# Moving the first batch's layer norm rows to ScalarE, and reordering three short pieces of work in a fused attention and FFN kernel

## The chip, the cores and the metric

The kernel runs on one core of one Trainium2 chip. Its engines are TensorE (PE in the rows, its weight loads PEld), VectorE (DVE), ScalarE (ACT) and GpSimd (POOL); SyncE (SP) only issues DMAs. The metric is the time of one execution on the device, in microseconds (us). Three executions of the kernel before took 380.25, 382.51 and 382.8 us. A fourth, the profiled one, took 379.53 us, of which 377.7 us lie between its first and its last instruction (the span).

## What is computed

```python
def reference(x, Wqkv, bqkv, Wo, bo, gate_t, up_t, down_t, gate_s, up_s, down_s):   # x: [4, 512, 512]
    xn = layernorm(x)                                   # over the last axis, no gain, no shift
    q, k, v = split(xn @ Wqkv + bqkv)                   # one head, 128 wide
    out = softmax(q @ k.T / sqrt(128)) @ v
    s = out @ Wo + bo
    gate = xn @ (gate_t * gate_s[:, None]).T            # gate_t, up_t: [1792, 512], entries -1, 0, 1
    up = xn @ (up_t * up_s[:, None]).T
    y = (silu(gate) * up) @ (down_t * down_s[:, None]).T
    return x + s * silu(y)
```

All inputs are float32 or int32. The kernel multiplies in float16 and keeps the precision by splitting each float32 operand in a high part (its float16 cast) and a low part (what the cast leaves), so that most products are done twice or three times. Layer norm's `rsqrt` is a bit trick followed by Newton steps on VectorE.

## The kernel before

The four batches of 512 rows are worked off one after the other. For batch `b`, TensorE runs fourteen "chunks" of 128 hidden columns (`gate_chunk(b, c)`: 8 matmuls for the gate, 8 for the up product, each 128x512), and at the end `down_group(b)`. Between the chunks stand the pieces of attention: `project_qk`, `scores`, `project_v`, `probs_times_v`, `project_o`. The order of the work on each engine is written out by hand, engine by engine; every engine runs its own list in order, and semaphores join them. A wait therefore holds everything that stands behind it on its engine.

One chunk passes through four engines: TensorE fills the gate bank, ScalarE takes the tanh (L447), VectorE multiplies twice (L714, L720, which writes `hidden`), ScalarE casts it to `hid_hi` (L452), GpSimd subtracts to get `hid_lo` (L344). The banks are doubled: TensorE may begin the gate of chunk `c` when VectorE has read that of chunk `c - 2`.

The first batch has no earlier batch to hide its layer norm behind. Its four tiles of 128 rows are loaded by SyncE; VectorE makes mean and `rstd` of each tile by a chain of ten small steps; the rows are normalised in place by GpSimd for tiles 0 and 1 (L349) and by VectorE for tiles 2 and 3 (L653); TensorE transposes each tile through a matmul with the identity (L939), ScalarE copies the transposed halves to `xn_hi` (L387), VectorE subtracts to get `xn_lo` (L666), and `first_chunk` begins (L1066). Matmuls on a matrix of ones (L1075, counts in `WARM_UP`) fill TensorE's time until then: `WARM_UP[0]` at the very start, `WARM_UP[1 + t]` ahead of the transposes of tile `t`, `WARM_UP[5]` ahead of the first chunk. GpSimd also issues the loads of the gate and up weights (L317, `load_gate_up(k)`: two loads of 256 KB for chunks `2k` and `2k + 1`) and of the down weights (L320).

Queries, keys and values of a batch are read from PSUM by ScalarE into float32 (L393, L398, L403), cast by VectorE (L671, `take_qkv_hi`), and their low part is subtracted by GpSimd (L334, `take_qkv_lo`). `scores(0)` waits for the low parts of queries and keys, `probs_times_v(0)` (L1003) for that of the values. In the same stretch the second batch is normalised: statistics (L577, L583), ten Newton steps (`layernorm_newton(1)`, L605 to L614), the rows themselves (`layernorm_apply(1)`, L660), their float16 cast on ScalarE (L412, `take_rows_hi`) and the low part on GpSimd (L328, `take_rows_lo`), from where SyncE transposes them by DMA. After `probs_times_v(0)` ScalarE reads the result (L434), VectorE splits it (`split_o`, L702 and L704), and `project_o(0)` needs both halves (L1020, L1023).

Of the kernel before, what the change touches and what calls it, by code (L numbers as in the profile page):

```python
# [5 lines left out]
ALU = mybir.AluOpType  # L6
# [18 lines left out]
def gated_attention_ffn(nc, x, wqkv, bqkv, wo, bo, gate_t, up_t, down_t, gate_s, up_s, down_s, out):  # L25
# [8 lines left out]
    HT = TT // 2  # L34
    WARM_UP = (14, 8, 3, 3, 2, 3)
    LN_STEPS = 13
# [13 lines left out]
    with ExitStack() as ctx:  # L50
# [50 lines left out]
        mean = mean_var[:, :, 0]  # L101
        var_eps = sb("var_eps", [P, TT], F32)
        rs_y = sb("rs_y", [P, 3, TT], F32)
        rs_scaled = sb("rs_scaled", [P, TT], F32)
# [76 lines left out]
        ln_step = sem("ln_step")  # L181
        first_ln_step = [sem(f"first_ln_step{t}") for t in range(TT)]
        first_xn_made = [sem(f"first_xn_made{t}") for t in range(TT)]
        xn_made = sem("xn_made")
# [122 lines left out]
        def _(pool):  # L307
# [14 lines left out]

            def take_rows_lo(b):
                for t in range(TT):
                    pool.wait_ge(xrows_hi_made, (b - 1) * TT + (t + 1))
                    if b >= 2:
                        pool.wait_ge(xlo_turned[t], (b - 1) * 16)
                    nc.gpsimd.tensor_tensor(xn_rows_lo[:, t, :], x_sb(b)[:, t, :], xn_rows_hi[:, t, :],  # L328
                                            ALU.subtract).then_inc(xrows_lo_made, 1)
# [16 lines left out]

            def first_apply(t):
                pool.wait_ge(first_ln_step[t], FIRST_LN_STEPS)
                nc.gpsimd.tensor_scalar(x_sb(0)[:, t, :], x_sb(0)[:, t, :], mean[:, t:t + 1], rstd[:, t:t + 1],  # L349
                                        ALU.subtract, ALU.mult).then_inc(first_xn_made[t], 1)  # L350

            pool.wait_ge(x_loaded[0][1], 16)
            load_gate_up(0)
            first_apply(0)
            first_apply(1)
            load_gate_up(1)
            load_gate_up(2)
            for b in range(B):
                for c in range(FC):
                    take_hidden_lo(b, c)  # L360
                    if b == 0 and c < 4:
                        load_gate_up(c + 3)
                    if b == 0 and c == 3:
                        take_qkv_lo(0, range(0, 2))
                    if b == 0 and c == 6:
                        take_rows_lo(1)
                    if b == 0 and c == 7:
                        take_qkv_lo(0, range(2, 3))
                    if b == 0 and 6 <= c < 6 + B:
                        load_down(c - 6)  # L370
                    if c == (10 if b == 0 else 6):
                        if b == 0:
                            pool.wait_ge(rows_loaded, 32)
                        add_bo(b)
                    if c == (11 if b == 0 else 7) and b + 1 < B:
                        take_qkv_lo(b + 1, range(0, 2))
                    if c == (12 if b == 0 else 8) and b + 1 < B:
                        take_qkv_lo(b + 1, range(2, 3))
                if b + 2 < B:
                    take_rows_lo(b + 2)  # L380

        @block.scalar
        def _(act):
            def take_first_xn_hi(h):
                act.wait_ge(xt_full, h + 1)
                for g in range(2):
                    nc.scalar.activation(first_part(xn_hi, h, g), xt_bank(h, g), ACT.Copy).then_inc(xhi_made, 1)  # L387
# [79 lines left out]
            def square_wqkv(n):  # L467
# [5 lines left out]
            nc.scalar.activation(qkv_hi[:, 1, 0:FC], gu_scale[:], ACT.Square,  # L473
                                 accum_out=square_parts[:, 2:3]).then_inc(gu_square_made, 1)
            take_first_xn_hi(0)
            take_first_xn_hi(1)
# [96 lines left out]
        def _(dve):  # L573
# [64 lines left out]
            def first_newton(t, k):  # L638
# [7 lines left out]
                else:  # L646
                    new = rstd[:, col] if n == 2 else rs_y[:, n + 1, col]
                    nc.vector.scalar_tensor_tensor(out=new, in0=rs_u[:, n, col], scalar=(3.0, 12.0, 768.0)[n], in1=y,
                                                   op0=ALU.add, op1=ALU.mult).then_inc(first_ln_step[t], 1)

            def first_apply(t):
                dve.wait_ge(first_ln_step[t], FIRST_LN_STEPS)
# [128 lines left out]
            first_negate(2)  # L781
            first_variance(3)
            first_guess(2)
            first_negate(3)
            first_newton(2, 0)
            first_guess(3)
            for k in range(1, 6):
                first_newton(2, k)
                first_newton(3, k - 1)
            nc.vector.tensor_scalar(tanh_scale[:], gate_s_sb[:], 0.5 / XN_SCALE, None,  # L790
                                    ALU.mult).then_inc(scales_made, 1)
            first_newton(3, 5)
            first_apply(2)
            first_apply(3)
            dve.wait_ge(gu_norm_full, 1)
# [36 lines left out]
            layernorm_variance(1)  # L832
            layernorm_newton(1)
            take_qkv_hi(0, 0)
            take_qkv_hi(0, 1)
            gate_chunk(0, 4)
            dve.wait_ge(norm_step, NORM_STEPS + 2)
# [21 lines left out]
            take_probs_lo(0, 3)  # L859
            layernorm_apply(1)  # L860
            gate_chunk(0, 7)
            take_qkv_hi(0, 2)
            gate_chunk(0, 8)
            layernorm_stats(2)
# [304 lines left out]
```

## Time and profile before

| | us |
|---|---|
| executions | 380.25, 382.51, 382.8 |
| the profiled execution | 379.53 |
| its span | 377.7 |
| TensorE busy | 366.7 (97%) |
| VectorE busy | 217.9 (58%) |
| ScalarE busy | 136.7 (36%) |
| GpSimd busy | 123.8 (33%) |

Busy time is the time in which an engine ran an instruction; the records of matmuls overlap, so that two matmuls that follow one another at once start 0.216 us apart although each is shown with 0.38 us. The first number of a row of a timeline is the start in us from the first instruction, the second the time from there to the end of the row's last instruction. A bracket gives the idle time of the engine just before the row and what ended it.

### The profile page before, as it was taken

What the parts mean: (1) busy time and instruction counts of PE and PEld (TensorE: products, weight loads), DVE (VectorE), ACT (ScalarE), POOL (GpSimd) and SP (SyncE); (2) the same over time, 40 slices, a digit from 0 to 9 for tenths busy, and PEclk for the clock granted to TensorE, in tenths of its full rate; (3) what the DMA queues carried; (4) which work ended last, traced back from release to release, by engine and by line L of the source; (5) the groups of instructions that cost most, each with busy time, mean ns of one, the idle gap of its engine ahead of it and who ended that gap; (6) DMA issues with size and microseconds to landing.
All of it is one profiled execution on the core that took longest, in us unless ns stands there. A gap on an engine that the chain in (4) does not pass through costs nothing.

```text
span 377.7 us, 5411 instructions
## 1 busy us (share of the span) xinstructions
PE 366.7 (97%) x2090; PEld 190.6 (50%) x2090; DVE 217.9 (58%) x453; ACT 136.7 (36%) x239; POOL 123.8 (33%) x115
## 2 busy tenths in 40 slices
PE   8899896999999999999999999999999999999996
PEld 8544362446456444464447444464447544444445
DVE  6669787564757655358647755334346755543336
ACT  1373564423312744333402653333211464334101
POOL 3655337643600234432700132542300114333100
PEclk9999999999999999999999999999999999999999
DMA  7999444990014445000011544000001451000011
GB/s 166 326 296 162 56 97 94 134 94 3 14 44 136 93 106 156 13 0 3 0 56 51 148 98 97 2 0 3 0 28 57 139 85 28 0 2 0 1 57 56
DMA packets 54586, 27.37 MB, mean 72 GB/s; under 512 B 39329, under 2 KB 48545, under 8 KB 54561
## 3 DMA queue, kind: packets, MB, share of 16 engines
q1 hardware_dynamic: 39504, 21.51, 21.4%
q0 software_dynamic: 14624, 5.51, 13.6%
q8 instruction: 16, 0.26, 0.3%
q14 instruction: 10, 0.07, 0.1%
q10 hardware_dynamic: 432, 0.02, 0.1%
HBM read 20.99 MB, written 4.19 MB: 67 GB/s over the span
## 4 chain that ended last, share of the span: by engine, by line
PE 86%; DVE 7%; POOL 3%; ACT 2%; issue 1%; DMA 1%; SPq 0%; DVEq 0%
PE psum L933 49%; PE psum L1055 26%; PE psum L950 3%; PE psum L955 1%; POOL x_both L349 1%; DVE hidden L720 1%; PE psum L1003 1%; POOL qkv_lo L334 1%; PE psum L1023 1%; PE psum L1020 1%; PE psum L1004 1%; PE psum L1021 1%; PE psum L1009 1%; DMA x_both<-in_x 1%; DVE x_both L660 1%
## 5 line engine op out<-in xcount | busy, mean ns | idle before, releaser
L344 POOL TENSOR_TENSOR hid_lo<-hidden,hid_hi 128x512 f16<-128x512 f32 x56 | 65.2, 1164 | 207.4 <-ACT hid_hi L452 207.3
L1055 PE MATMUL psum<-down_w,hid_hi 128*128 128x512 f16 (+2 forms) x336 | 88.8, 308 | 0.0
L1055 PE MATMUL psum<-down_w,hid_lo 128*128 128x512 f16 (+2 forms) x336 | 88.4, 308 | 0.0
L933 PE MATMUL psum<-xn_hi,up_w 128*128 128x512 f16 x220 | 83.4, 379 | 0.0
L933 PE MATMUL psum<-xn_lo,up_w 128*128 128x512 f16 x220 | 83.4, 379 | 0.0
L933 PE MATMUL psum<-xn_lo,gate_w 128*128 128x512 f16 x220 | 83.4, 379 | 0.0
L933 PE MATMUL psum<-xn_hi,gate_w 128*128 128x512 f16 x220 | 83.4, 379 | 0.0
L452 ACT ACTIVATE hid_hi<-hidden 128x512 f16<-128x512 f32 x56 | 35.2, 629 | 96.8 <-DVE hidden L720 96.8
L714 DVE SCALAR_TENSOR_TENSOR gate_act<-gate_act,psum 128x512 f32<-128x512 f32 x56 | 38.4, 685 | 54.4 <-ACT gate_act L447 54.3
L720 DVE SCALAR_TENSOR_TENSOR hidden<-gate_act,hid_scale,psum 128x512 f32<-128x512 f32 x56 | 41.9, 748 | 12.2 <-PE psum L933 11.1
L447 ACT ACTIVATE gate_act<-psum,tanh_scale 128x512 f32<-128x512 f32 x56 | 38.1, 680 | 27.0 <-PE psum L933 25.3
L1055 PEld LDWEIGHTS psum<-down_w,hid_lo 128*128 128x128 f16 x336 | 32.9, 98 | 20.9
L1055 PEld LDWEIGHTS psum<-down_w,hid_hi 128*128 128x128 f16 x336 | 32.9, 98 | 20.9
L457 ACT ACTIVATE probs<-probs 128x512 f32<-128x512 f32 (+2 forms) x24 | 11.7, 488 | 74.8 <-DVE probs L729 74.8
L933 PEld LDWEIGHTS psum<-xn_lo,up_w 128*128 128x128 f16 x220 | 21.5, 98 | 26.0
L933 PEld LDWEIGHTS psum<-xn_hi,up_w 128*128 128x128 f16 x220 | 21.5, 98 | 26.0
L933 PEld LDWEIGHTS psum<-xn_hi,gate_w 128*128 128x128 f16 x220 | 21.6, 98 | 25.3 <-DVE gate_act L714 0.7
L933 PEld LDWEIGHTS psum<-xn_lo,gate_w 128*128 128x128 f16 x220 | 21.5, 98 | 24.7
L729 DVE TENSOR_TENSOR probs<-psum,half_down_s 128x512 f32<-128x512 f32 (+2 forms) x24 | 12.3, 512 | 37.4 <-PE psum L1055 36.9
L671 DVE CAST qkv_hi<-wqkv_sb 128x512 f16<-128x512 f32 x12 | 7.0, 588 | 21.0 <-ACT wqkv_sb L393 11.1
L334 POOL TENSOR_TENSOR qkv_lo<-wqkv_sb,qkv_hi 128x512 f16<-128x512 f32 x12 | 14.1, 1177 | 11.7 <-DVE qkv_hi L671 11.7
L696 DVE SCALAR_TENSOR_TENSOR probs_lo<-probs,probs_scale,probs_hi 128x512 f16<-128x512 f32 x16 | 12.3, 771 | 7.1 <-DVE probs_scale L688 4.1
(127 smaller groups left out, 405.9 us busy)
## 6 DMA issues: line engine op xcount, KB each, us to landing
x_both<-in_x SPq DMA_DIRECT2D x16, 256.0 KB, 4.9
x_out<-in_x SPq DMA_DIRECT2D x16, 256.0 KB, 3.7
out<-x_out SPq DMA_DIRECT2D x12, 256.0 KB, 2.0
gate_w<-in_gate_t POOLq DMA_DIRECT2D x7, 256.0 KB, 6.6
up_w<-in_up_t POOLq DMA_DIRECT2D x7, 256.0 KB, 8.3
down_w<-in_down_t POOLq DMA_DIRECT2D x4, 448.0 KB, 10.3
wqkv_sb<-in_wqkv SPq DMA_DIRECT2D x2, 384.0 KB, 5.8
out<-x_out SPq DMA_DIRECT2D x4, 128.0 KB, 1.7
```

Of the source, the lines that this page charges most:

```text
L334: nc.gpsimd.tensor_tensor(qkv_lo[:, n, :], qkv_f32[:, n, :], qkv_hi[:, n, :], ALU.subtract).then_inc(qkv_lo_made, 1)
L344: nc.gpsimd.tensor_tensor(hid_lo[:, c, :], hidden[:, c % 2, :], hid_hi[:, c, :], ALU.subtract).then_inc(lo_made, 1)
L447: nc.scalar.activation(gate_act[:, c % 2, :], gate_bank(c), ACT.Tanh, scale=tanh_scale[:, c:c + 1]).then_inc(gtanh_made, 1)
L452: nc.scalar.activation(hid_hi[:, c, :], hidden[:, c % 2, :], ACT.Copy).then_inc(hi_made, 1)
L457: nc.scalar.activation(y_tanh[:, n % 2, lo:hi], half_y[:, n % 2, lo:hi], ACT.Tanh).then_inc(ytanh_made, 1)
L696: nc.vector.scalar_tensor_tensor(out=probs_lo[:, t, :], in0=probs[:, t, :], scalar=probs_scale[:, t:t + 1], in1=probs_hi[:, t, :], op0=ALU ...
L714: nc.vector.scalar_tensor_tensor(out=gate_act[:, c % 2, :], in0=gate_act[:, c % 2, :], scalar=1.0, in1=gate_bank(c), op0=ALU.add, op1=ALU. ...
L720: nc.vector.scalar_tensor_tensor(out=hidden[:, c % 2, :], in0=gate_act[:, c % 2, :], scalar=hid_scale[:, c:c + 1], in1=up_bank(c), op0=ALU ...
L729: nc.vector.tensor_tensor(half_y[:, n % 2, lo:hi], down_bank(n, lo, hi), half_down_s[:, lo:hi], ALU.mult).then_inc(halfy_made, 1)
L933: last = nc.tensor.matmul(out, stationary, moving, start=(n == 0), stop=(n == len(terms) - 1))
L950: nc.tensor.matmul(bank, w[:, j, cols], xn_hi[:, b % 2, j, :], start=(j == 0 and w is wqkv_hi), stop=False)
L1055: last = nc.tensor.matmul(down_bank(n, lo, hi), half[:, c, bass.ts(t, P)], down_w[:, c, lo:hi], start=(c == 0 and half is hid_hi), stop=(c ...
```

## The change

Four things are done. (1) The rows of tiles 0, 1 and 2 of the first batch are normalised by ScalarE, as `x * rstd + shift`, with `shift = -mean * rstd` from a new small VectorE instruction for each of these tiles; GpSimd normalises none, VectorE only tile 3. GpSimd thus issues its first six weight loads one after the other, and the counts of warm-up matmuls become 12, 9, 1, 2, 1, 3 (28 in all, before 33). (2) VectorE casts queries and keys of the first batch ahead of the second batch's Newton steps, not behind them. (3) VectorE writes the rows of tiles 0 and 1 of the second batch where it wrote all four, and those of tiles 2 and 3 behind chunk 7 and the cast of the values. (4) GpSimd takes the values' low part ahead of the low parts of rows 2 and 3, and each of the four loads of down weights is issued one chunk later.

```diff
-    WARM_UP = (14, 8, 3, 3, 2, 3)
+    WARM_UP = (12, 9, 1, 2, 1, 3)
...
         @block.gpsimd
...
             pool.wait_ge(x_loaded[0][1], 16)
-            load_gate_up(0)
-            first_apply(0)
-            first_apply(1)
-            load_gate_up(1)
-            load_gate_up(2)
+            for k in range(3):
+                load_gate_up(k)
...
                     if b == 0 and c == 6:
-                        take_rows_lo(1)
+                        take_rows_lo(1, range(0, HT))
                     if b == 0 and c == 7:
                         take_qkv_lo(0, range(2, 3))
-                    if b == 0 and 6 <= c < 6 + B:
-                        load_down(c - 6)
+                        take_rows_lo(1, range(HT, TT))
+                    if b == 0 and 7 <= c < 7 + B:
+                        load_down(c - 7)
...
         @block.scalar
+            def first_apply(t):
+                act.wait_ge(first_shift_made[t], 1)
+                nc.scalar.activation(x_sb(0)[:, t, :], x_sb(0)[:, t, :], ACT.Identity, bias=shift[:, t:t + 1],
+                                     scale=rstd[:, t:t + 1]).then_inc(first_xn_made[t], 1)
...
+            for t in range(TT - 1):
+                first_apply(t)
             take_first_xn_hi(0)
             take_first_xn_hi(1)
...
         @block.vector
+            def first_shift(t):
+                dve.wait_ge(first_ln_step[t], FIRST_LN_STEPS)
+                nc.vector.scalar_tensor_tensor(out=shift[:, t:t + 1], in0=mean[:, t:t + 1], scalar=-1.0,
+                                               in1=rstd[:, t:t + 1], op0=ALU.mult,
+                                               op1=ALU.mult).then_inc(first_shift_made[t], 1)
...
             first_variance(3)
+            first_shift(0)
+            first_shift(1)
...
                 first_newton(3, k - 1)
+            first_shift(2)
...
             first_newton(3, 5)
-            first_apply(2)
-            first_apply(3)
+            first_apply(TT - 1)
...
             layernorm_variance(1)
-            layernorm_newton(1)
             take_qkv_hi(0, 0)
             take_qkv_hi(0, 1)
+            layernorm_newton(1)
             gate_chunk(0, 4)
...
-            layernorm_apply(1)
+            layernorm_apply(1, range(0, HT))
             gate_chunk(0, 7)
             take_qkv_hi(0, 2)
+            layernorm_apply(1, range(HT, TT))
             gate_chunk(0, 8)
             layernorm_stats(2)
```

On VectorE, between the variance of the second batch and chunk 4 of the first, there stands before (an order listing; `rs_t`, `rs_u`, `rs_y` and `rstd` belong to the Newton steps, the CAST makes the high parts of queries and keys, `gate_act` is the beginning of chunk 4):

```order
L597 TENSOR_SCALAR rs_y<-var_eps 128x4
L606 TENSOR_TENSOR rs_t<-rs_y 128x4
L609 SCALAR_TENSOR_TENSOR rs_u<-rs_t,var_eps 128x4
L614 SCALAR_TENSOR_TENSOR rs_y<-rs_u,rs_y 128x4
L606 TENSOR_TENSOR rs_t<-rs_y 128x4
L609 SCALAR_TENSOR_TENSOR rs_u<-rs_t,var_eps 128x4
L614 SCALAR_TENSOR_TENSOR rs_y<-rs_u,rs_y 128x4
L605 TENSOR_SCALAR rs_scaled<-rs_y 128x4
L606 TENSOR_TENSOR rs_t<-rs_y 128x4
L609 SCALAR_TENSOR_TENSOR rs_u<-rs_t,var_eps 128x4
L614 SCALAR_TENSOR_TENSOR rstd<-rs_u,rs_scaled 128x4
L671 CAST qkv_hi<-wqkv_sb 128x512 x2
```

The two casts now stand ahead of all ten Newton steps, right behind the bit trick that starts them:

```order
L599 TENSOR_SCALAR rs_y<-var_eps 128x4
L679 CAST qkv_hi<-wqkv_sb 128x512 x2
L608 TENSOR_TENSOR rs_t<-rs_y 128x4
L611 SCALAR_TENSOR_TENSOR rs_u<-rs_t,var_eps 128x4
L616 SCALAR_TENSOR_TENSOR rs_y<-rs_u,rs_y 128x4
L608 TENSOR_TENSOR rs_t<-rs_y 128x4
```

On GpSimd, around chunk 7 of the first batch, there stands before (`xn_rows_lo` are the low parts of the second batch's rows, `qkv_lo` that of the values, `down_w` the loads of down weights):

```order
L344 TENSOR_TENSOR hid_lo<-hidden,hid_hi 128x512 x3
L328 TENSOR_TENSOR xn_rows_lo<-x_both,xn_rows_hi 128x512 x4
L320 DMA down_w<-in_down_t 128x14x128
L344 TENSOR_TENSOR hid_lo<-hidden,hid_hi 128x512
L334 TENSOR_TENSOR qkv_lo<-wqkv_sb,qkv_hi 128x512
L320 DMA down_w<-in_down_t 128x14x128
```

and now:

```order
L346 TENSOR_TENSOR hid_lo<-hidden,hid_hi 128x512 x3
L330 TENSOR_TENSOR xn_rows_lo<-x_both,xn_rows_hi 128x512 x2
L346 TENSOR_TENSOR hid_lo<-hidden,hid_hi 128x512
L336 TENSOR_TENSOR qkv_lo<-wqkv_sb,qkv_hi 128x512
L330 TENSOR_TENSOR xn_rows_lo<-x_both,xn_rows_hi 128x512 x2
L322 DMA down_w<-in_down_t 128x14x128
```

Two of the four subtractions and the load no longer stand ahead of the values' low part; they stand behind it.

## Rows read from the trace of the kernel before

**Rows 1.** The page, busy time of each engine.

```profile
PE 366.7 (97%) x2090; PEld 190.6 (50%) x2090; DVE 217.9 (58%) x453; ACT 136.7 (36%) x239; POOL 123.8 (33%) x115
```

**Rows 2.** Waits of TensorE, 10 to 100 us: total, times, longest.

```profile
PE psum L1003 <- POOL qkv_lo L334: 2.9, 1, 2.9
PE psum L939 <- POOL x_both L349: 2.3, 2, 1.5
PE psum L933 <- POOL qkv_lo L334: 1.1, 1, 1.1
```

**Rows 3.** Timeline of TensorE: start, length, what (idle before it).

```profile
15.96 1.02 PE L1066 MATMUL psum<-xn_hi,gate_w 128*128 128x512 f16 x4
...
40.27 0.39 PE L933 MATMUL psum<-qkv_hi 128*128 128x512 f16 x1 [1.12 <-POOL qkv_lo L334]
...
65.86 0.39 PE L1003 MATMUL psum<-pt_sb,qkv_hi 128*128 128x512 f16 x1 [2.88 <-POOL qkv_lo L334]
```

**Rows 4.** The chain that ended last: start, length, engine, line.

```profile
68.62 3.45 PE psum L933 x16
72.07 0.22 PE psum L1020
```

**Rows 5.** Timeline, the first batch's rows and their transposes.

```profile
8.35 4.13 POOL L349 TENSOR_SCALAR x_both<-x_both,mean_var,rstd 128x512 f32<-128x512 f32 x2 [1.99 <-DVE rstd L648]
...
10.06 0.16 DVE L648 SCALAR_TENSOR_TENSOR rstd<-rs_u,rs_y 128x1 f32<-128x1 f32 x1
...
10.52 1.39 DVE L653 TENSOR_SCALAR x_both<-x_both,mean_var,rstd 128x512 f32<-128x512 f32 x2
...
15.21 1.08 ACT L387 ACTIVATE xn_hi<-psum 128x512 f16<-128x512 f32 x2 [0.91 <-PE psum L939]
```

**Rows 6.** Timeline of ScalarE, 128x512 with pointers for both bias and scale.

```profile
42.17 0.78 ACT L418 ACTIVATE probs<-psum,neg_max,score_scale 128x512 f32<-128x512 f32 x1 [1.51 <-DVE neg_max L679]
```

**Rows 7.** DMA: GpSimd's queue, 18.7 to 27.7 us; then the load issued at 13.24.

```profile
q0 software_dynamic: 1256, 0.62, 50.4%
...
up_w<-in_up_t POOLq DMA_DIRECT2D x1, 256.0 KB, 8.4
```

**Rows 8.** Timeline around the casts of queries and keys.

```profile
34.77 1.17 POOL L344 TENSOR_TENSOR hid_lo<-hidden,hid_hi 128x512 f16<-128x512 f32 x1 [2.34 <-ACT hid_hi L452]
...
34.96 1.01 DVE L609 SCALAR_TENSOR_TENSOR rs_u<-rs_t,var_eps 128x4 f32<-128x4 f32 x1
...
35.73 0.69 ACT L398 ACTIVATE wqkv_sb<-psum,bias 128x512 f32<-128x512 f32 x1
...
36.40 0.16 DVE L609 SCALAR_TENSOR_TENSOR rs_u<-rs_t,var_eps 128x4 f32<-128x4 f32 x1
...
36.68 0.75 POOL L317 DMA_DIRECT2D up_w<-in_up_t  x1
...
37.84 2.38 POOL L334 TENSOR_TENSOR qkv_lo<-wqkv_sb,qkv_hi 128x512 f16<-128x512 f32 x2 [0.41 <-DVE qkv_hi L671]
```

**Rows 9.** Timeline, the second batch's rows and chunk 8's tanh.

```profile
54.28 2.75 DVE L660 TENSOR_SCALAR x_both<-x_both,mean_var,rstd 128x512 f32<-128x512 f32 x4
...
60.50 0.68 ACT L447 ACTIVATE gate_act<-psum,tanh_scale 128x512 f32<-128x512 f32 x1
```

**Rows 10.** Line L660, durations of one in ns: least, median, most.

```profile
L660 DVE TENSOR_SCALAR x_both<-x_both,mean_var,rstd x4: 532/534/1376, 54.3 to 55.7; 128x512 f32<-128x512 f32 x4
```

**Rows 11.** Timeline, chunk 9 on ScalarE and the split of attention's output.

```profile
66.47 0.63 ACT L452 ACTIVATE hid_hi<-hidden 128x512 f16<-128x512 f32 x1 [2.55 <-DVE hidden L720]
...
69.38 1.21 DVE L702 CAST oT_hi<-wo_sb 128x512 f16<-128x512 f32 x1 [2.94 <-ACT wo_sb L434]
70.62 0.69 DVE L704 TENSOR_TENSOR oT_lo<-wo_sb,oT_hi 128x512 f16<-128x512 f32 x1
```

**Rows 12.** Timeline, the first two groups of warm-up matmuls (two records each).

```profile
1.14 5.78 PE L1075 MATMUL psum<-ones 128*128 128x128 f32 x28 [1.14 <-POOL ones L309]
...
6.90 2.03 PE L1075 MATMUL psum<-ones 128*128 128x128 f32 x16
```

More of the change, by code:

```diff
@@ L102, in gated_attention_ffn @@
         var_eps = sb("var_eps", [P, TT], F32)
+        shift = sb("shift", [P, TT], F32)
         rs_y = sb("rs_y", [P, 3, TT], F32)
@@ L182, in gated_attention_ffn @@
         first_ln_step = [sem(f"first_ln_step{t}") for t in range(TT)]
+        first_shift_made = [sem(f"first_shift_made{t}") for t in range(TT - 1)]
         first_xn_made = [sem(f"first_xn_made{t}") for t in range(TT)]
@@ L321, in load_down, with take_rows_lo @@
                                down_t[q].rearrange("p (c h) -> p c h", c=FC)).then_inc(down_loaded, 16)
-            def take_rows_lo(b):
-                for t in range(TT):
+            def take_rows_lo(b, tiles=range(TT)):
+                for t in tiles:
                     pool.wait_ge(xrows_hi_made, (b - 1) * TT + (t + 1))
@@ L345, in take_hidden_lo @@
                                         ALU.subtract).then_inc(lo_made, 1)
[L347 to L350, printed above, removed]
             pool.wait_ge(x_loaded[0][1], 16)
-            load_gate_up(0)
-            first_apply(0)
-            first_apply(1)
-            load_gate_up(1)
-            load_gate_up(2)
+            for k in range(3):
+                load_gate_up(k)
             for b in range(B):
```

## The prediction

> **What bounds the kernel.** The page's first part says that TensorE is busy for 97% of the span [rows 1], so a gain can only come from the little time in which it is idle or does nothing useful. The waits of TensorE say where that is: behind the first 10 us there are three, and none after 66 us [rows 2]. The timeline gives their place. The first chunk begins at 15.96; what TensorE did until then was warm-up, transposes and waiting. The scores begin at 40.27 behind a wait for GpSimd's low part of the keys, and `probs_times_v` at 65.86 behind a wait for that of the values [rows 3]. Sixteen matmuls that follow one another take 3.45 us, 0.216 each [rows 4], while a record shows 0.38; so each idle time of rows 3 is 0.16 too short, and the two waits cost 1.28 and 3.04 us. The most that the change could take from them is 4.32 us, beside what the start gives. All later matmuls follow one another up to the last few us, so what TensorE gains by 72 us comes out at the end.
>
> **Part 1, the start.** GpSimd takes 4.13 us for two tiles, and it is the wait for these rows that TensorE shows [rows 2, 5]. The new way, step by step: `rstd` of tiles 0 and 1 is ready when GpSimd starts, 8.35; the two shifts add 0.25 (a small VectorE step has 0.16, and the two overlap) [rows 5]. ScalarE starts at 8.6. One operation of 128x512 with pointers for scale and bias takes 0.78, with a pointer for the bias alone 0.69 [rows 6, 8]; back to back they follow a bit closer, and I take 0.65: tiles 0 and 1 are done at 9.9. Tile 2's `rstd` ends at 10.22 [rows 5], with its shift 10.45, so ScalarE has tile 2 done at 11.15, and VectorE tile 3 at about 11.5 (two tiles took it 1.39, it now writes one [rows 5]). TensorE transposes tile 2 at 11.2, does one warm-up and transposes tile 3 until 12.35 (by 2.03 us for 16 records [rows 12] I estimate 0.45 to 0.5 for the four records of a tile, and 0.25 for a warm-up). ScalarE's copy of the second half then starts at 12.4, where it started at 15.21 before; the first chunk came 0.75 behind that start [rows 3, 5], now at 13.2. **Gain 2.75.** Bounds: with 0.58 or 0.85 for each ScalarE operation 2.95 or 2.5; I keep 2.4 to 3.1. The counts of warm-ups cost nothing, since three of them (0.75) end before the second half is copied.
>
> What this could run into is weights. Chunk 2 stands behind the 32 matmuls of two chunks and some small ones, for which I put 0.5: at 15.96 + 6.9 + 0.5 = 23.4 before, and at 20.6 now. The later of its two loads was issued at 13.24 and landed 8.4 later, at 21.6 [rows 7]. Both are now issued some 6 us earlier. Even if they didn't begin before 12.48, when GpSimd had its rows done [rows 5]: beside SyncE's loads its queue moved 1256 packets in 9 us [rows 7], two loads of 256 KB in packets of 512 bytes are 1024, hence 7.3 us, and they land at 19.8. That is 0.8 ahead of the need. If it lands at 21.6 all the same, TensorE stands 1.0 us at chunk 2, but only it: the scores wait for GpSimd (part 2), so of this 1.0 about 0.1 is left at 40 us. I cost it at nothing.
>
> From here on I count in the times of before, as if part 1 were not there, and add its 2.75 at the end.
>
> **Part 2, queries and keys.** ScalarE has the keys at 35.73 + 0.69 = 36.42 [rows 8]; the casts are now done at 36.9, where the Newton steps held them until 38. But GpSimd, which needs them, issues chunk 6's weights until 36.68 + 0.75 = 37.43. The two subtractions (2.39) then start at 37.47 and not at 37.84 [rows 8], the scores at 39.9: **gain 0.37** of 1.28. The other end is 1.28, if the low parts came at once.
>
> The Newton steps now lie beside these two subtractions. One of them, beside `hid_lo` of 34.77 to 35.94, took 1.01 us and ended at 35.97, with the subtraction; the same step alone took 0.16 [rows 8]. So a step that starts beside a GpSimd subtraction ends with it. Three of ten steps come before 37.47, one between the subtractions, the rest after 39.85: the chain ends at 40.9, chunk 4 leaves VectorE at 42.4, the row maxima start 1.25 later than before (relative to TensorE 1.6). TensorE doesn't wait for that, as it runs two chunks ahead; softmax has idle time that takes up most of it, and I let **0.4** of it through to the second batch's rows. The Trainium skill (GPSIMD Engine Reference, Key points) has GpSimd share its SBUF interfaces with VectorE, with contention for VectorE's 2-port modes and for instructions with two SBUF inputs. It gives no time; the trace gives 1.01 against 0.16. By it the 0.4 is there; without it the chain would end at 38.9 and the 0.4 would be nothing.
>
> **Part 3, the values.** Before, VectorE wrote four tiles of rows from 54.28 to 57.03 [rows 9]; the longest took 1.38 and was the last, the others 0.53 [rows 10]. With two, chunk 7 starts 1.75 earlier, less the 0.4: `hidden` at 57.05. ScalarE casts it (0.63) and reads the values: 58.25. VectorE's cast 0.45 more, GpSimd is done with chunk 7's `hid_lo` at 59.6 and with the values' low part at 60.8. TensorE needs it at 65.86 - 3.04 - 0.37 = 62.45 [rows 3]: **the wait goes altogether, 3.04**, with 1.6 to spare. Even two holds of 0.7 leave it gone.
>
> What is late next is `project_o`. Chunk 8's tanh now stands on ScalarE behind the rows of tiles 2 and 3, and these on VectorE behind the cast of the values. From `hidden` of chunk 7: 0.6 + 0.55 (ScalarE) + 0.5 (cast) + 0.95 (two tiles) + 0.6 (ScalarE's cast of tile 3) = 3.2, so tanh at 60.3 where it was at 60.50 [rows 9]. That is with no hold. The cast and the two tiles fall beside chunk 7's `hid_lo` and the values' low part, 1.16 each: all held, it is 1.7 later. I take half, 0.9 later than before, since the held one of rows 10 was one of four. Behind the tanh come chunk 8, the third batch's statistics and chunk 9, all on VectorE without a pause; then ScalarE's cast for chunk 9, done at 67.1 before [rows 11], now at 68.0. Only behind this does ScalarE read attention's output: 68.7. The cast `oT_hi` took 1.21 beside a `hid_lo` [rows 11], as it again would: 69.65; `oT_lo` 0.69 more: 70.35. TensorE would like to start `project_o` at 72.07 - 3.41 = 68.66 [rows 4] and `oT_lo` 0.43 later. It starts at 69.7 and waits once more for 0.25: **a new wait of 1.25**. Ends: none (everything unheld), and 2.4 (everything held, some of it twice).
>
> The down loads are issued one chunk later, behind work whose last wait is far ahead of `down_group`; attention's sums of `bo` likewise. The second batch's DMA transposes move by less than 1 us against TensorE. I cost these at nothing; their cover is the two chunks of 3.45 us between `project_o` and the next projections' last part.
>
> **Sum.** 2.75 + 0.37 + 3.04 - 1.25 = **4.9 us**. The profiled execution took 379.53, so 374.6 for its like. But it was quicker than all three timed ones (median 382.51): the median less 4.9 is 377.6, the mean of all four, 381.3, less 4.9 is 376.4. I predict 377.0.
>
> **The rivals.** (a) *No new wait*: VectorE's large operations miss GpSimd's, as three of four did in rows 10. Then 2.75 + 3.41 = 6.15, time 375.8. For it: tile rows in 0.53. Against: VectorE and GpSimd now work at the same things at the same time, and `oT_hi` was held already. Chance 0.22. (b) *The new wait eats more*: 2.4, so a gain of 3.75, or less if weights cost some too; time 378.3. Chance 0.18. (c) *The start gives little*: ScalarE or the third tile's chain is later than I think, or the weights of chunk 1 aren't there, so that the first chunk comes 1.5 earlier only: gain 3.65 or less, 378.5. Against: each duration is in a row. Chance 0.08. (d) *Slower*: TensorE's clock. The first 14 warm-ups took 5.78 us, the next eight 2.03 [rows 12], so each took 0.41 and then 0.25: it starts at the lower of its levels (1.2 GHz) and has risen to the higher (2.4) behind this unbroken work. The change takes away two of the 14, and five of 33 in all. If TensorE fell back and did the first chunks at the lower level, each 0.216 would be 0.43; it decides at 4.9 us of work (23 matmuls), and for 1% slower than before it takes 40, the first chunk and one and a half more: some 386. Against: the pause ahead of tile 0's transposes was 1.5 (the warm-ups end at 8.93, half of GpSimd's 4.13 us at 10.4 [rows 5, 12]) and the pace held; now tile 0 is there at 9.3, and the warm-ups end at about 8.7. The Trainium skill (TensorE: Matmul & The Clock Gate, Part 1) says that the warm-up is a matter of time, not of a number of matmuls; by it two fewer change nothing, and the trace can't tell, as it has one rise only. Chance 0.04.
>
> **How the numbers follow.** The forecast has 0.48. A measurement of this kernel tells about 1%, 3.8 us, from no change. The forecast lies 1.1 above that, (a) clearly, (b) and (c) around it: faster by over 1% 0.66, within 1% 0.30, slower 0.04. The range goes from (a) with the quicker of the executions, 373.8, to a gain of 2.4 against the median, 380.2.
>
> **What would show it.** L1066 starts at 13.2 and not at 15.96; tiles 0 and 1 on ScalarE at 8.6. The scores start 3.1 earlier than 40.27 and still wait for GpSimd. Some Newton step behind the casts takes about 1 us. No wait at L1003; one at L1020 or L1023 for `oT_hi` and `oT_lo`, 1.25 in all, and no other behind it. I am wrong if TensorE waits at chunk 2 and that isn't given back at the scores, if the new wait is gone or above 2.4, or if a wait shows behind 75 us.

## The result, and the profile after

Four executions of the changed kernel took 375.27, 375.38, 375.57 and 377.04 us (median 375.48); four of the kernel before 380.25 to 382.8 (median 382.44). The ratio estimated from all of them is 0.985, 95% interval 0.981 to 0.989; that of the two medians is 0.982, and it flatters the change, since the kernel before has a median of 380.8 in the 57 executions of it that were timed beside the experiments (e1). The forecast was 377.0, with faster by over 1% as the likeliest outcome.

The profiled execution took 375.57 us. Its page begins:

```profile
span 373.7 us, 5394 instructions
...
PE 365.6 (98%) x2080; PEld 189.2 (51%) x2080; DVE 221.8 (59%) x455; ACT 138.6 (37%) x242; POOL 119.5 (32%) x113
```

So between the two profiled executions the span fell by 4.0 us, while the medians are 7.0 apart. The 4.0 are read from the traces first; what the timed executions gain beyond them takes most of the experiments.

The waits of TensorE from 7 us on, which answer to [rows 2]:

```profile
PE psum L1031 <- DVE oT_hi L710: 1.7, 1, 1.7
PE psum L950 <- ACT x_both L381: 0.9, 1, 0.9
PE psum L944 <- POOL qkv_lo L336: 0.8, 1, 0.8
```

The wait for the values' low part is gone. One for `oT_hi`, at the output projection, is new. In the timeline of TensorE (start, length, idle before), which answers to [rows 3, 4]:

```profile
13.29 1.02 PE L1077 MATMUL psum<-xn_hi,gate_w 128*128 128x512 f16 x4
...
37.24 0.39 PE L944 MATMUL psum<-qkv_hi 128*128 128x512 f16 x1 [0.75 <-POOL qkv_lo L336]
...
67.72 0.38 PE L1031 MATMUL psum<-wo_hi,oT_hi 128*128 128x512 f16 x1 [1.74 <-DVE oT_hi L710]
67.94 0.38 PE L1032 MATMUL psum<-wo_lo,oT_hi 128*128 128x512 f16 x1
68.36 0.39 PE L1034 MATMUL psum<-wo_hi,oT_lo 128*128 128x512 f16 x1
```

The first chunk came at 15.96 and comes at 13.29, 2.67 earlier; the scores came at 40.27 and come at 37.24, 3.03 earlier. For the output projection the same view of the kernel before has

```profile
71.91 0.38 PE L1020 MATMUL psum<-wo_hi,oT_hi 128*128 128x512 f16 x1
```

(the 72.07 of [rows 4] is from the view of the chain, which puts this matmul 0.16 later). It came at 71.91 and comes at 67.72, 4.19 earlier, and loses 0.20 again where `oT_lo` is late (0.42 between two starts, for 0.22). From there to the end the trace lists no wait of TensorE, and the 3.99 arrive as 4.0 at the end.

How VectorE and GpSimd get there, in the stretch of the values, which answers to [rows 9 to 11] (timelines of VectorE, ScalarE and GpSimd, put together by time):

```profile
55.70 1.16 POOL L346 TENSOR_TENSOR hid_lo<-hidden,hid_hi 128x512 f16<-128x512 f32 x1
55.75 1.40 DVE L679 CAST qkv_hi<-wqkv_sb 128x512 f16<-128x512 f32 x1 [1.18 <-ACT wqkv_sb L403]
57.07 1.83 DVE L668 TENSOR_SCALAR x_both<-x_both,mean_var,rstd 128x512 f32<-128x512 f32 x2
57.22 1.39 POOL L336 TENSOR_TENSOR qkv_lo<-wqkv_sb,qkv_hi 128x512 f16<-128x512 f32 x1 [0.36 <-DVE qkv_hi L679]
59.47 0.67 ACT L447 ACTIVATE gate_act<-psum,tanh_scale 128x512 f32<-128x512 f32 x1
...
65.97 0.67 ACT L434 ACTIVATE wo_sb<-psum,bias 128x512 f32<-128x512 f32 x1
66.67 0.91 DVE L710 CAST oT_hi<-wo_sb 128x512 f16<-128x512 f32 x1 [1.27 <-ACT wo_sb L434]
67.61 0.69 DVE L712 TENSOR_TENSOR oT_lo<-wo_sb,oT_hi 128x512 f16<-128x512 f32 x1
```

In the kernel before the cast of the values met nothing on GpSimd:

```profile
59.59 0.43 DVE L671 CAST qkv_hi<-wqkv_sb 128x512 f16<-128x512 f32 x1 [1.18 <-ACT wqkv_sb L403]
```

Now it takes 1.40: it begins beside chunk 7's `hid_lo` and ends 0.29 behind it. The two tiles of rows take 1.83 for about 1.0: the second begins beside the values' low part and ends 0.29 behind it, and that subtraction in turn takes 1.39 for 1.16. So chunk 8's tanh starts at 59.47.

### The profile page after: what moved, and what is told of

It reads as the page before. It is cut to its first block, busy times and chain, and to the rows that moved or that the text cites. A ratio compares the mean times of both kernels' runs of the same rounds, so it can differ in the third digit from the quotient of the medians.

```text
span 373.7 us, 5394 instructions
## 1 busy us (share of the span) xinstructions
PE 365.6 (98%) x2080; PEld 189.2 (51%) x2080; DVE 221.8 (59%) x455; ACT 138.6 (37%) x242; POOL 119.5 (32%) x113
## 3 DMA queue, kind: packets, MB, share of 16 engines
HBM read 20.99 MB, written 4.19 MB: 67 GB/s over the span
## 4 chain that ended last, share of the span: by engine, by line
PE 87%; DVE 8%; ACT 2%; issue 1%; DMA 1%; SPq 0%; DVEq 0%
PE psum L944 49%; PE psum L1066 26%; PE psum L961 4%; PE psum L966 2%; DVE gate_act L722 1%; PE psum L1034 1%; PE psum L1031 1%; PE psum L1032 1%; DMA x_both<-in_x 1%; DVE hidden L728 1%; DVE x_both L668 1%; DVE qkv_hi L679 1%; PE psum L1015 1%; PE psum L1020 1%; PE psum L1014 1%
## 5 line engine op out<-in xcount | busy, mean ns | idle before, releaser
L944 PEld LDWEIGHTS psum<-xn_hi,gate_w 128*128 128x128 f16 x220 | 21.6, 98 | 25.3 <-DVE gate_act L722 0.7
L679 DVE CAST qkv_hi<-wqkv_sb 128x512 f16<-128x512 f32 x12 | 8.8, 736 | 20.1 <-ACT wqkv_sb L393 10.7
```

The costliest lines, as they stand in the source:

```text
L679: nc.vector.tensor_copy(qkv_hi[:, n, :], qkv_f32[:, n, :]).then_inc(qkv_hi_made, 1)
L944: last = nc.tensor.matmul(out, stationary, moving, start=(n == 0), stop=(n == len(terms) - 1))
```

## The experiments

**e1, the kernel before against itself.** No edit.

> The kernel before, unchanged, timed against itself: what a comparison of this kernel can tell from nothing. Its profiled execution was 3 us quicker than the median of the timed ones (379.53 against 382.4), while the change's agreed with its own (375.57 against 375.48). Theory A (chance of one execution): the spread is spread and the ratio is 1.00 within 0.005. Theory B (clock): in most executions of the kernel before, TensorE's clock rises later than in the profiled one; then the slower of these executions list a mean granted clock below 1.000 (about 0.99, since 3 us lost at half speed are 6 us of 378 at 0.5), and the quick ones 1.000.

Ratio 1.000 (0.996 to 1.003). But the executions are not spread evenly. The 57 of the kernel before that were timed beside the experiments (these 12 are not among them) have a median of 380.8 and fall in four groups by the mean granted clock that is listed with each: 13 at 1.000 with spans of 377.4 to 378.2, 18 at 0.995 with 378.4 to 379.1, 18 at 0.991 with 380.1 to 381.0, 8 at 0.987 with 381.7 to 382.0. The profiled execution of the kernel before, with 377.7, was of the quickest group. This one's was of the slowest, and shows where the clock was low (the columns are the stretch, its length, busy time and number for PE, PEld, DVE, ACT and POOL, the granted clock, DMA share, GB/s):

```profile
8.00:11.00 3.00, 0.89 (x9) 0.77 (x8) 3.00 (x20) 0.00 (x0) 2.90 (x2) 1.00 1.24 259
11.30:18.00 6.70, 6.08 (x30) 5.79 (x29) 2.26 (x8) 1.80 (x4) 3.93 (x5) 0.50 1.08 334
18.20:69.00 50.80, 46.82 (x257) 22.81 (x257) 38.02 (x85) 27.01 (x52) 25.55 (x25) 1.00 0.76 136
69.40:72.70 3.30, 3.30 (x9) 1.18 (x8) 0.00 (x0) 0.39 (x1) 3.28 (x4) 0.50 1.55 143
72.80:380.00 307.20, 305.36 (x1743) 154.91 (x1741) 168.38 (x318) 105.26 (x181) 84.89 (x72) 1.00 0.22 50
```

TensorE was granted 0.50, its lower level of 1.2 GHz, in two stretches: from 11.3, behind 3 us in which it had been busy for 0.89, and from 69.4, just behind the 2.9 us wait for the values. In the second the first six matmuls behind the wait still start 0.22 apart; from the seventh (69.51) on they start 0.43 apart:

```profile
68.99 0.38 PE L1003 MATMUL psum<-pt_sb,qkv_hi 128*128 128x512 f16 x1
69.21 0.50 PE L1004 MATMUL psum<-pt_sb,qkv_lo 128*128 128x512 f16 x1
69.51 0.63 PE L1003 MATMUL psum<-pt_sb,qkv_hi 128*128 128x512 f16 x1
69.94 0.63 PE L1004 MATMUL psum<-pt_sb,qkv_lo 128*128 128x512 f16 x1
```

Theory B, as to the place, is half right: the clock doesn't rise late, it falls again, at the start's pauses and behind the values' wait. From group to group the span grows by 1.1 to 1.8 us. The stretch of 3.3 us behind the values' wait is one such step. That of 6.7 us at the start is two: the first chunk came at 18.23 in this execution, for 15.96. The Trainium skill (TensorE: Matmul & The Clock Gate, Part 1) has the gate set by "how busy the PE has been recently", and says that the hardware looks at this independently of when a kernel starts, so that the same kernel changes over at different points. The trace fits both: idle time stands ahead of each fall, and the same wait of 2.9 us is followed by a fall in this execution and by none in that of [rows 3].

**e2, the start's pauses filled, in the kernel before.**

```diff
-    WARM_UP = (14, 8, 3, 3, 2, 3)
+    WARM_UP = (14, 14, 6, 3, 2, 3)
```

> The kernel before with warm-up counts 14, 14, 6, 3, 2, 3 in place of 14, 8, 3, 3, 2, 3: nine more warm-up matmuls, in TensorE's pauses ahead of the transposes of tiles 0 and 1 (1.5 and 0.7 us). No work is made earlier. Theory B (the pauses delay the rise of the clock): median about 3 us lower than the kernel before, near 379.5, ratio 0.992, all clocks 1.000. Theory A: the same as before, ratio 1.00 within 0.003, or up to 0.3 us slower if the last warm-ups end behind the rows.

Ratio 0.998 (0.996 to 1.001), median 380.86 for 380.83: by the time alone this is theory A. The clocks say more. Three of twelve executions have clock 1.000 and nine 0.995 or 0.996; none has less. So the start's pauses are needed for the groups at 0.991 and 0.987 (26 of the 57), and one fall is left. Its place in this profile:

```profile
15.00:64.00 49.00, 46.70 (x256) 22.86 (x255) 36.39 (x83) 27.78 (x52) 23.27 (x24) 1.00 0.83 158
65.40:68.60 3.20, 2.95 (x7) 1.04 (x8) 0.79 (x2) 0.63 (x1) 3.18 (x4) 0.50 1.74 165
```

It is the one behind the values' wait. The expectations that all clocks would be 1.000 and the median 3 us lower were wrong; they had only the start's pauses in them.

**e3, the first part alone.** The changed kernel with the casts, the rows (on VectorE and on GpSimd) and the down loads where they were.

> The change's first part alone: ScalarE writes the rows of tiles 0 to 2, shifts, warm-up counts 12, 9, 1, 2, 1, 3, weight loads issued at once; casts, rows and down loads as before. In the profile L1077's counterpart starts at 13.3, the waits of 1.28 ahead of the scores and 3.04 ahead of probs times V are back, no wait at the output projection: span 377.7 - 2.7 = 375.0. Theory B adds to this what the clock gives in the timed runs: median gain 2.7 + 3, near 376.7, ratio 0.985. Theory A: gain 2.7, ratio 0.993.

Median 377.97, ratio 0.991 (0.987 to 0.994): theory A's 0.993 lies in the interval, theory B's 0.985 doesn't. B had counted on both falls going, and only those of the start could. One of six executions has clock 1.000 (span 374.8, 2.8 below the mean of the kernel before's own quick group), five 0.995 with 376.1 to 376.4; in the profiled one, one of the five, the fall stands behind the values' wait, from 63.5 us. This profile also shows what the forecast had feared and then set aside. TensorE's timeline:

```profile
21.64 0.39 PE L942 MATMUL psum<-xn_hi,gate_w 128*128 128x512 f16 x1 [1.08 <-DMA up_w<-in_up_t]
```

and the later of the two loads, in the DMA issues of 6.8 to 7.4 us (KB, us to landing):

```profile
up_w<-in_up_t POOLq DMA_DIRECT2D x1, 256.0 KB, 14.8
```

Chunk 2's weights were issued at 6.79 and landed at 21.6. TensorE waited 1.1 us for them, and nothing of it was left at the scores: they started 24.4 us behind the first chunk, as in the kernel before (40.27 - 15.96 = 24.3).

**e4, parts 2 to 4 alone.** The kernel before with the casts ahead of the Newton steps, the rows divided, GpSimd's two exchanges and the down loads one chunk later.

> Parts 2 to 4 alone (casts ahead of the Newton steps, rows 2 and 3 behind the values' cast, values' low part ahead of them on GpSimd, down loads one chunk later), the start as before. Profile: first chunk at 15.96, scores 0.37 earlier, no wait ahead of probs times V, a new wait of 2.1 in all at the output projection: span 377.7 - 1.3 = 376.4. Theory B: the start's pauses are those of before, so the median gains 1.3 only, ratio 0.9965. Theory A: the same 1.3. If the orders had a part in the 3 us that the profile doesn't show, the gain would be 4 and the ratio 0.989.

Median 379.46, ratio 0.995 (0.992 to 0.998): a gain near the 1.3 forecast, and the 0.989 lies outside. In the profile the waits are as said, 1.7 (and 0.2) at the output projection and none at the values, span 376.2 for 376.4 expected. Of twelve executions five have a clock of 0.998 or more (376.1 to 376.7), six 0.995, one 0.991. The profiled execution is of the five, so no trace shows where the other seven fell. With e2 and e3 beside it the likely place is the start, whose pauses are those of before; but the new wait of 1.7 is in this kernel too.

**e5, the long pauses filled, nothing made earlier.** The kernel before with e2's counts and thirteen matmuls of no use in place of the values' wait:

```diff
             def probs_times_v(b):
-                pe.wait_ge(qkv_lo_made, (b + 1) * 3)
                 pe.wait_ge(exp_made, b * TT + 1)
+                if b == 0:
+                    for _ in range(13):
+                        nc.tensor.matmul(O_BANK[:, 0:P], ones[:], ones[:], start=True, stop=True)
+                pe.wait_ge(qkv_lo_made, (b + 1) * 3)
```

> The kernel before, its three pauses filled and none removed: warm-up counts 14, 14, 6, 3, 2, 3 and thirteen more warm-up matmuls (0.24 each, 3.0 in all) ahead of probs times V of the first batch. No work of the kernel is made earlier. Theory B2 (TensorE falls to its lower level behind the start's pauses and behind the wait of 3.04, in some executions and not in others; each time costs 1.3 to 1.6 us): all executions at 377.5 to 377.9 of span and clock 1.000, median near 379.5, spread below 0.6 us; against a kernel before that spreads from 379.2 to 383.6 the ratio is about 0.996. Rival (the falls come from something else, DMA or chance): the same three or four groups of spans as in the kernel before, median about 381, ratio 1.00.

Ten of twelve executions have spans of 377.4 to 377.7 and a clock of 0.999 or 1.000, two 379.8 and 381.1 at 0.996; median 379.43, against 380.54 for the kernel before on the same chip (ratio 0.997, 0.994 to 1.000). Its profile's span is 377.7, that of the kernel before, and the waits left are of 0.5 and less: no work came earlier, yet the median is 1.1 lower. The interval of the ratio just reaches 1.000; the groups are what decides. Ten of twelve executions are in the quickest, where the kernel before on this chip had four of 17. So the falls hang on the idle time. The rival predicted the old groups and fails; the two slow ones stay unexplained.

**e6, the third batch's statistics out of the chain to the output projection.** On VectorE, in the changed kernel:

```diff
             gate_chunk(0, 8)
-            layernorm_stats(2)
             gate_chunk(0, 9)
             split_o(0)
+            layernorm_stats(2)
             layernorm_variance(2)
```

> The changed kernel with the third batch's four statistics (2.4 us of VectorE) behind split_o of the first batch, not ahead of its chunk 9. Theory: the new wait of 2.1 us at the output projection comes from the chain tanh of chunk 8, statistics, chunk 9, cast for chunk 9, reading of O. Without the statistics in it the reading of O moves from 65.97 to about 64.9 and oT_hi to 65.6 to 66.4: the wait falls from 1.90 + 0.2 to between 0.1 and 0.9, span 373.7 - 1.6 = 372.1, range 371.6 to 372.8. Rival: the wait is due to the hold of oT_hi beside chunk 9's hid_lo, then it stays above 1.5.

Span 373.2, outside the forecast range, and 0.3 of what it is lower lies at the start (first chunk at 13.03). The median, 375.25, is that of the changed kernel (375.27 in e10): alone the edit gains nothing. The waits of TensorE:

```profile
PE psum L950 <- ACT x_both L381: 1.1, 1, 1.1
PE psum L944 <- POOL qkv_lo L336: 0.8, 1, 0.8
PE psum L1031 <- DVE oT_hi L710: 0.7, 1, 0.7
PE psum L961 <- ACT attn L442: 0.6, 1, 0.6
```

The wait at L1031 fell from 1.7 to 0.7, so the statistics were in its chain and the rival falls. But most of the gain went into a new wait of 0.6 at the second batch's projections: chunk 10 is now late on VectorE behind the same statistics, and ScalarE's `attn` behind chunk 10's cast. This profile also has the longest hold of all, a Newton step of the third batch that begins beside GpSimd's issue of a down load (73.47) and ends with the `attn` addition behind it (77.10):

```profile
73.57 3.56 DVE L611 SCALAR_TENSOR_TENSOR rs_u<-rs_t,var_eps 128x4 f32<-128x4 f32 x1
```

**e7, part 2 undone.** The changed kernel with `layernorm_newton(1)` ahead of the casts of queries and keys.

> The changed kernel with part 2 undone: the Newton steps stand ahead of the casts of queries and keys again. The scores start at 37.6 and not at 37.23; VectorE's first Newton step is held 1 us and not 2.2, and chunk 4 and the row maxima come about 1 us earlier. Theory (part 2 gives nothing, as the output projection is bound by VectorE's and ScalarE's chain behind it): the output projection starts within 0.4 of 67.72, span 373.7 within 0.4 (perhaps 0.2 to 0.4 lower). Rival (part 2's 0.37 us reach the end): span 374.1.

All six executions took 374.65 to 374.78 (median 374.74, 0.5 below the 375.27 of the changed kernel in e10); the span is 372.9, 0.8 below the changed kernel's, more than the 0.4 allowed. The scores come 0.34 later behind the first chunk (24.29 for 23.95), as forecast, and the output projection 0.6 earlier (its wait is 0.8 and not 1.7). The other 0.2 are the start, which differs by as much between executions. Where it comes from: VectorE in the changed kernel, and the Newton step that is held in this one.

```profile
33.79 1.28 DVE L679 CAST qkv_hi<-wqkv_sb 128x512 f16<-128x512 f32 x1 [0.24 <-ACT wqkv_sb L398]
34.98 2.22 DVE L608 TENSOR_TENSOR rs_t<-rs_y 128x4 f32<-128x4 f32 x1
...
34.74 2.44 POOL L336 TENSOR_TENSOR qkv_lo<-wqkv_sb,qkv_hi 128x512 f16<-128x512 f32 x2
```

```profile
32.04 1.01 DVE L611 SCALAR_TENSOR_TENSOR rs_u<-rs_t,var_eps 128x4 f32<-128x4 f32 x1
```

One step on four numbers a lane takes 2.22 us, until both of GpSimd's subtractions are done; ahead of the casts the longest hold is 1.01. The cast of the keys ahead of it took 1.28, begun beside GpSimd's issues of chunk 6's weights (the second from 33.99 to 34.75) and ended 0.3 behind them; the cast of the queries, beside the first issue, took 0.54. Which instruction is caught differs between executions. In e10's, of the same changed kernel, it was the cast of the keys, past the issue and the first subtraction, so that GpSimd could begin the second only at 36.14:

```profile
33.86 2.20 DVE L679 CAST qkv_hi<-wqkv_sb 128x512 f16<-128x512 f32 x1 [0.35 <-ACT wqkv_sb L398]
35.98 0.15 DVE L608 TENSOR_TENSOR rs_t<-rs_y 128x4 f32<-128x4 f32 x1
36.16 1.15 DVE L611 SCALAR_TENSOR_TENSOR rs_u<-rs_t,var_eps 128x4 f32<-128x4 f32 x1
```

There the scores started 24.20 behind the first chunk, so part 2 gave 0.1 and not 0.36. Part 2 by itself costs more than it gives. The rival (0.37 reach the end) is refuted.

**e8, a better order.** The changed kernel with e6's edit and four more:

```diff
-    WARM_UP = (12, 9, 1, 2, 1, 3)
+    WARM_UP = (12, 12, 1, 2, 1, 3)
...                                  # GpSimd
                     take_hidden_lo(b, c)
+                    if b == 0 and c == 3:
+                        take_qkv_lo(0, range(0, 2))
                     if b == 0 and c < 4:
                         load_gate_up(c + 3)
-                    if b == 0 and c == 3:
-                        take_qkv_lo(0, range(0, 2))
...                                  # ScalarE
-            take_hidden_hi(0, 9)
             evacuate_o(0)
+            take_hidden_hi(0, 9)
...                                  # VectorE
             take_qkv_hi(0, 1)
-            layernorm_newton(1)
             gate_chunk(0, 4)
+            layernorm_newton(1)
```

> The changed kernel with five more edits: the third batch's statistics behind split_o; ScalarE reads O ahead of its cast for chunk 9; GpSimd takes the low parts of queries and keys ahead of chunk 6's weight loads; the Newton steps stand behind chunk 4; three more warm-ups ahead of tile 0's transposes. Theory: the wait of 0.91 at the scores goes (low parts done at about 35.9 where TensorE arrives at 36.3), that of 2.1 at the output projection goes, so span 373.7 - 3.0 = 370.7 and all executions at clock 1.000, median 372.6, ratio to the kernel before 0.979. Rival: with TensorE 0.9 earlier the chain to the output projection is late by just that, and a wait of 0.5 to 1.5 stays there: span 371.5 to 372.2.

Span 371.8, median 373.47, ratio 0.980 (0.977 to 0.983), all clocks 1.000. The waits of TensorE:

```profile
PE psum L950 <- ACT x_both L381: 0.7, 1, 0.7
PE psum L961 <- ACT attn L442: 0.6, 1, 0.6
PE psum L944 <- DMA up_w<-in_up_t: 0.3, 1, 0.3
```

The span is 1.1 above the theory's 370.7. Both waits that it aimed at are gone, and that for chunk 2's weights, 0.3, now counts, since no wait behind it swallows it. The 0.6 are those of e6; the rival has the span right and the wait in the wrong place.

**e9, the last wait.** The kernel of e8 with the third batch's statistics behind chunk 11 and its variance and Newton steps behind chunk 12:

```diff
             split_o(0)
-            layernorm_stats(2)
-            layernorm_variance(2)
             gate_chunk(0, 10)
...
             finish_attn(0)
-            layernorm_newton(2)
             gate_chunk(0, 11)
+            layernorm_stats(2)
...
             gate_chunk(0, 12)
+            layernorm_variance(2)
+            layernorm_newton(2)
             take_qkv_hi(1, 2)
```

> The kernel of e8 with the third batch's statistics behind chunk 11, its variance and Newton steps behind chunk 12, so that none of them stands between split_o and chunk 10 or between the attention sums and chunk 11. Theory: e8's last wait, 0.76 us at the second batch's projections for ScalarE's attn, comes from chunk 10 being late on VectorE behind these statistics; it goes, and the span falls from 371.8 to 371.0 (0.3 less again if the weights of chunk 2 land in time in this execution), all clocks 1.000, median about 372.8. Rival (the wait is ScalarE's own queue behind its cast for chunk 10): it stays, span 371.8.

Span 370.5, median 372.32 (372.18 to 373.62), ratio 0.976 (0.972 to 0.979) to the kernel before. The rival (the wait stays) is refuted. Between 7 and 100 us the trace lists no wait of TensorE, and the page has

```profile
PE 365.7 (99%) x2086; PEld 190.0 (51%) x2086; DVE 216.9 (59%) x455; ACT 139.1 (38%) x242; POOL 119.7 (32%) x113
```

**e10, the changed kernel again.**

> The changed kernel once more, with more executions: how often TensorE's clock falls in it. The wait at the output projection is 1.9 us long and that ahead of tile 0's transposes 0.9. Theory: with pauses of this size most executions stay at clock 1.000 (span near 373.6), about a quarter lose one stretch (0.995, span 375.1), none loses two; median 375.5. Rival: the share of executions with a fall is like that of the kernel before (over half), median 376.8.

All six executions have clock 1.000 and spans of 373.4 to 373.6, median 375.27, ratio 0.983 (0.979 to 0.986). With the four of the result one of ten has a fall (377.04 us, clock 0.995), fewer than the quarter forecast; it wasn't profiled, so its place isn't known. The kernel before had at least one in 44 of 57.

## Why the prediction was right, and where not

**Part 1** was right to 0.1 us: ScalarE began at 8.64 (8.6 forecast), the first chunk at 13.29 (13.2), a gain of 2.67 (2.75). TensorE's wait for the rows is 0.9 ahead of tile 0, for 2.3 in two pieces.

**Chunk 2's weights** were rightly costed at nothing, but the reason held only in part. I had 19.8 at the latest from the queue's rate. They landed at 18.8 in the profile after (issued at 7.14, 11.6 to landing), but at 21.6 in e3, and in four of the five other profiles that issue them so early at 20.2 to 21.0. Where TensorE did wait for them, in e3, it was the second argument, that the scores wait for GpSimd anyway, that carried the term.

**Part 2**: the gain at the scores is 0.36, forecast 0.37, for the reason given (GpSimd's weight loads). In e10 it was 0.1. The cost beside it was seen and put too low. I had the casts done at 36.9, three Newton steps ahead of the subtractions and one between them. The cast of the keys, 0.45 in my sum, took 1.28, so that it ended at 37.74 in the times of before; no step came ahead of the subtractions or between them, and the first was held for both, 2.22. Of the delay 0.6 reached the second batch's rows and not 0.4 (e7), so the part as a whole is a loss.

**Part 3**: the wait of 3.04 went altogether, and the new one came where it was forecast, by the chain that was forecast. Its size is the term that was wrong: 1.90 + 0.20 = 2.10, for 1.25. Of the 0.85 that are missing 0.16 are a reading: TensorE would have come to the output projection at 71.91 - 3.41 = 68.50 and not at 68.66. The other 0.7 come from the step "I take half": both the cast and the second tile behind it were held in full, and chunk 8's tanh started at 59.47, which is 60.50 - 2.67 + 1.64, where I had put + 0.9. I had read one tile in four of [rows 10] as a chance of one in four. But that tile began at 55.65, and GpSimd's subtraction at 55.56: it was the only one of the four that began beside GpSimd's work. In all seven profiles with the new order of the rows (the changed kernel, e4 and e6 to e10) the cast took 1.39 or 1.40 and the two tiles 1.83. Here what decides is not chance but what GpSimd runs at that moment, and the change puts both on the same rows at the same time. The Trainium skill (GPSIMD Engine Reference, Key points) says that GpSimd shares its SBUF interfaces with VectorE, with contention for some of VectorE's instructions. These rows agree; how long an instruction is held that sentence doesn't say.

**The sum** for two like executions was 4.9 and is 4.0; the difference is the 0.85 of the new wait. The 4.0 lie nearer to rival (b), a gain of 3.75 with the new wait at 2.4, than to the forecast.

**The forecast time** was 377.0 and the median 375.48, although this sum was too high. That the time came so near is luck: the gain in the waits was 0.9 less than forecast, the clock gave something that no term had, and the four executions of the kernel before happened to be slow, three of them of the time of the group at 0.991. Against the median of 57, 380.8, the ten executions of the changed kernel (median 375.3) gain 5.5: 4.0 from the waits and about 1.5 from the clock; the rest of the 7.0 is the choice of executions. I had seen that the profiled execution was quicker than the timed ones and averaged over it, in place of asking why. Rival (d) had TensorE's clock as a danger to the changed kernel. The runs show it as a cost of the kernel before (e1), tied to its idle time (e2, e5), most of which the change takes away in both places (e3, e4, e10). That a wait of TensorE's can cost more than its length was missing from every term: 1.1 to 1.8 us on top for the wait of 3.04 in most executions, and as much or twice as much for the pauses at the start in about half.

## What to carry to other kernels

A wait of TensorE's can cost twice: its own length, and a stretch at half the clock behind it in some of the executions; one profiled execution shows only the one or the other, so the clocks of all executions are to be read beside it. Where a reordering puts VectorE's casts, row operations or small chained steps beside GpSimd's elementwise work, each of them is to be costed as ending with GpSimd's instruction (the casts and row operations 0.3 us behind it), not as running beside it. And behind a removed wait the next chain is bound by what was filled in while there was time: here statistics of a later batch, which cost nothing before and stand in the new wait.

## What the runs showed of the hardware

- TensorE's granted clock fell from 1.00 to 0.50 behind a wait of 2.9 us in the profiled executions of e1, e2 and e3, and not behind the same wait in that of the kernel before. Of the 18 executions of e2 and e3, in which it was the only long pause, 14 have the mean clock of one such stretch (0.995 or 0.996); of the changed kernel's ten, with a longest wait of 1.5 to 1.7, one has.
- A VectorE instruction on four numbers a lane took 2.22 us (0.16 when alone), held over two GpSimd subtractions in a row without getting in between them, and 3.56 in e6. A cast took 1.40 for 0.43 and ended 0.3 behind GpSimd's subtraction; beside GpSimd's issue of a load one cast took 1.28 (the keys') and one 0.54 (the queries').
- A load of 256 KB on GpSimd's DMA queue took 11.6 to 14.8 us to land in seven profiled executions that issued it at 6.8 to 7.1 us (11.6 in the changed kernel, 14.0 in e8, 14.8 in e3).
